# Rounding the expert weights in the DMA, parking shared-expert halves for the slot loop, and regrouping the engines' side work

## The diff under test

- The high parts of the expert blocks 3 to 10 are made by DMAs that POOL issues, from the expert weights in HBM straight into the rounded buffer; ACT makes only those of blocks 0 to 2. The low part of such a block waits for both transfers.
- Three shared steps instead of four run to their end in the pair loop. Steps 3 to 11 write the two halves of their `up` (SiLU of one, copy of the other) into a free part of the raw weight buffer (step 11 into one more) as soon as they are there; seven of them before the slot loop, two in it. Their product, high and low part are made in the slot loop, by DVE and ACT; so POOL's products and its late low parts are gone. One `down` runs before the slot loop, three in it.
- The variance plus epsilon and the shift of layer 1 move from POOL to DVE; the router weights' split moves ahead of the pair loop; layer 1's first `up` comes ahead of the second tile's transposes.
- PE gets 22 instead of 16 warm-up products and three more in each of the first five pair steps.
- The numbering of the late tiles' slots comes ahead of the first slot split on DVE; the late exponents and `find_weights` come later in the slot loop.

```diff
-WARM_UPS = (4, 4, 16)
+WARM_UPS = (4, 4, 22)
+FILLERS = 5
-BY_DVE, BEFORE_SLOTS = 4, 8
-AMONG_SLOTS = {3: 8, 5: 9, 10: 10, 13: 11}
-DOWNS_AMONG_SLOTS = {7: 2, 17: 3}
+CAST = SHARED_TILES + 1
+AT_ONCE, BEFORE_SLOTS = 3, 10
+UPS_AMONG_SLOTS = {2: 10, 4: 11}
+HIDDENS_AMONG_SLOTS = {1: 3, 2: 4, 3: 5, 6: 6, 7: 7, 8: 8, 11: 9, 12: 10, 13: 11}
+DOWNS_AMONG_SLOTS = {5: 1, 10: 2, 15: 3}
+        halves = [w_flat[:, 2 * TG * k:2 * TG * k + 2 * TG] for k in range(TOP * NT * D // (2 * TG))]
+        halves += [f32(c_hi[:, EA - 1, :])]
...
 # POOL
+            def weights_cast(b):
+                pool.dma_start(block_hi(b), w_expert[b - SHARED_TILES]).then_inc(cast_in[b - CAST], 16)
             def weights_lo(b):
-                pool.wait_ge(w_his, 2 * (b + 1))
+                if b < CAST:
+                    pool.wait_ge(w_his, 2 * (b + 1))
+                else:
+                    pool.wait_ge(w_in[b % RAW], 16 * (b // RAW + 1))
+                    pool.wait_ge(cast_in[b - CAST], 16)
-            def product(n):
-                pool.wait_ge(up_copied, n - BY_DVE + 1)
-                pool.tensor_tensor(hb[:, n % 2, :], hb[:, n % 2, :], sg[:, n % 2, :],
-                                   ALU.mult).then_inc(products, 1)
             for j in range(4):
                 gather_x(j)
-            norm(0, 0, 1)
+            scales(0, 0, 1, 1)
             for j in range(4, NT):
                 gather_x(j)
-                norm(0, j - 3, j - 2)
+                scales(0, j - 3, j - 2, j - 2)
+            weights_cast(CAST)
...
+            weights_cast(CAST + 1)
-            for b in range(1, 6):
+            for b in range(2, 6):
                 weights_lo(b)
+                weights_cast(CAST + b)
+            norm_2(0)
+            weights_cast(BLOCKS - 1)
...
-            hidden_lo(3)
-            product(4)
-            hidden_lo(4)
-            product(5)
-            hidden_lo(5)
-            product(6)
-            hidden_lo(6)
             for i in range(FIRST):
                 gather_slots(i)
-            product(7)
-            hidden_lo(7)
...
 # ACT
             def silu(n):
                 act.wait_ge(ups, n + 1)
...
+                    if n == AT_ONCE:
+                        act.wait_ge(w_los, BLOCKS)
+                    act.activation(halves_of(n)[:, 0:TG], up_of("shared", n)[:, 0:TG], ACT.Silu).then_inc(silus, 1)
+                    act.activation(halves_of(n)[:, TG:2 * TG], up_of("shared", n)[:, TG:2 * TG],
+                                   ACT.Copy).then_inc(up_copied, 1)
...
-                if i >= 3 and i + 1 < BLOCKS:
-                    weights_hi(i + 1)
...
+            silu(3)
             silu(4)
-            hidden_hi(4)
-            silu(5)
-            hidden_hi(5)
-            silu(6)
-            silu(7)
-            hidden_hi(6)
-            shared_copy(1)
-            hidden_hi(7)
             exponents(0, EARLY, 0)
-            exponents(EARLY, NT, 1)
+            for n in range(5, BEFORE_SLOTS):
+                silu(n)
...
 # DVE
+            dve.wait_ge(g_in, 16)
+            dve.tensor_copy(g_hl[:, :, 0:EB], g_raw[:, :, :]).then_inc(g_his, 1)
...
                 if i == 0:
+                    norm_stats(0, 5)
+                    norm_shift(4)
...
-                if i == 3:
-                    gate_weights()
...
+            number_slots(EARLY, NT)
             slot_split(0)
-            number_slots(EARLY, NT)
+            number_rows(FIRST, TILES, 1)
             slot_split(1)
-            number_rows(FIRST, TILES, 1)
             late_experts()
...
-                if i in AMONG_SLOTS:
-                    hidden(AMONG_SLOTS[i])
-                if i - 1 in AMONG_SLOTS:
-                    hidden_low(AMONG_SLOTS[i - 1])
+                if i in HIDDENS_AMONG_SLOTS:
+                    hidden(HIDDENS_AMONG_SLOTS[i])
+                if i - 1 in HIDDENS_AMONG_SLOTS:
+                    hidden_low(HIDDENS_AMONG_SLOTS[i - 1])
...
 # PE
             turn_ht(0)
+            pe.wait_ge(c_los, EA)
+            up_a(0)
             turn_ht(1)
...
+                if i < FILLERS:
+                    warm_up(3)
...
-                if i >= WEAVE:
+                if 0 <= i - WEAVE < AT_ONCE:
                     up(i - WEAVE)
...
             gate(2)
             down(0)
             turn_2(LAST)
-            up(4)
+            up(3)
             count(0, EARLY, 0)
             gate(LAST)
-            up(5)
-            up(6)
-            up(7)
-            down(1)
+            for n in range(4, 8):
+                up(n)
             number(0, EARLY, 0)
+            up(8)
             count(EARLY, NT, 1)
+            up(9)
```

More of the change, by code:

```diff
@@ L48 @@
 WEAVE = 9
-BY_DVE, BEFORE_SLOTS = 4, 8
-AMONG_SLOTS = {3: 8, 5: 9, 10: 10, 13: 11}
-DOWNS_AMONG_SLOTS = {7: 2, 17: 3}
+CAST = SHARED_TILES + 1
[3 more added lines that the diff above has]
+DOWNS_AMONG_SLOTS = {5: 1, 10: 2, 15: 3}
 UP_USES = [use for i in range(PAIRS + 2) for use in (("pair", i), ("shared", i - WEAVE))
-           if use[1] in range(PAIRS if use[0] == "pair" else STEPS)]
-UP_USES += [("shared", n) for n in range(PAIRS + 2 - WEAVE, BEFORE_SLOTS)]
-UP_USES += [use for i in range(TILES) for use in (("slot", i), ("shared", AMONG_SLOTS.get(i))) if use[1] is not None]
+           if use[1] in range(PAIRS if use[0] == "pair" else AT_ONCE)]
+UP_USES += [("shared", n) for n in range(AT_ONCE, BEFORE_SLOTS)]
+UP_USES += [use for i in range(TILES) for use in (("slot", i), ("shared", UPS_AMONG_SLOTS.get(i)))
+            if use[1] is not None]
 CONSTS = dict(before=P, iota_r=P, thr=EA + 1, p8=1, tval=NT, tile_m=NT, e_no=EA - 1, pair_no=PAIRS, p_no=1, p_neg=1,
@@ L193, in build @@
         source_row = sb("source_row", [P, TILES], I32)
+        w_flat = w_raw[:, :, :].rearrange("p a n -> p (a n)")
         passed_n = sb("passed_n", [1, TILES])
@@ L207, in build @@
         slot_out = [hm[:, 0, :], hm[:, 1, :], hm[:, 2, :], hid_a[:, 0, :]]
-        w_flat = w_raw[:, :, :].rearrange("p a n -> p (a n)")
         hid_s = w_flat[:, TOP * NT * D:TOP * NT * D + 2 * FB * P].rearrange("p (a n) -> p a n", a=2)
@@ L245, in build @@
         hid_los_dve = sem("hid_los_dve")
-        up_copied, products, shared_copied = sem("up_copied"), sem("products"), sem("shared_copied")
+        up_copied, shared_copied = sem("up_copied"), sem("shared_copied")
+        cast_in = [sem(f"cast_in{b}") for b in range(CAST, BLOCKS)]
         shared_added = sem("shared_added")
@@ L270, in block_lo, with halves_of @@
             return ws_lo[:, b, :] if b < SHARED_TILES else we_lo[:, b - SHARED_TILES, :]
[L272 to L279, removed]
+        def halves_of(n):
+            return halves[n - AT_ONCE]
         def hidden_low_done(eng, n):
-            if n < BEFORE_SLOTS:
+            if n < AT_ONCE:
                 eng.wait_ge(hid_los, n + 1)
             else:
-                eng.wait_ge(hid_los_dve, n - BEFORE_SLOTS + 1)
+                eng.wait_ge(hid_los_dve, n - AT_ONCE + 1)
         def slot_bank_of(i):
@@ L329, in _ @@
             sp.wait_ge(w_los, BLOCKS)
+            sp.wait_ge(hiddens, STEPS)
             results_stand(sp, TILES_0)
@@ L347, in gather_x, with scales, norm_2 @@
                                         bass.IndirectOffsetOnAxis(nat[:, j:j + 1], 0)).then_inc(x_in[j], 16)
[L349 to L355, removed]
+            def scales(layer, a, b, so_far):
+                pool.wait_ge(vars_ready[layer], so_far)
                 pool.tensor_tensor(rstd[:, layer, a:b], var_eps[:, layer, a:b], power[:, a:b],
                                    ALU.pow).then_inc(rstds[layer], 1)
-                pool.wait_ge(rstds[layer], norms[layer])
+            def norm_2(m):
+                a, b = 2 * m, 2 * m + 2
+                pool.wait_ge(moments[1], b)
+                pool.tensor_scalar(var_eps[:, 1, a:b], mv[:, 1, a:b, 1], EPS, None, ALU.add).then_inc(vars_ready[1], 1)
+                scales(1, a, b, m + 1)
+                pool.wait_ge(rstds[1], m + 1)
                 for t in range(a, b):
-                    pool.tensor_scalar(shift[:, layer, t:t + 1], mv[:, layer, t, 0:1], rstd[:, layer, t:t + 1], -1.0,
-                                       ALU.mult, ALU.mult).then_inc(shifts[layer], 1)
-            norms = [0, 0]
+                    pool.tensor_scalar(shift[:, 1, t:t + 1], mv[:, 1, t, 0:1], rstd[:, 1, t:t + 1], -1.0,
+                                       ALU.mult, ALU.mult).then_inc(shifts[1], 1)
+            def weights_cast(b):
+                pool.dma_start(block_hi(b), w_expert[b - SHARED_TILES]).then_inc(cast_in[b - CAST], 16)
             def weights_lo(b):
-                pool.wait_ge(w_his, 2 * (b + 1))
+                if b < CAST:
[3 more added lines that the diff above has]
+                    pool.wait_ge(cast_in[b - CAST], 16)
                 cols = block_cols(b)
@@ L410, in _ @@
                 gather_x(j)
-            norm(0, 0, 1)
+            scales(0, 0, 1, 1)
             for j in range(4, NT):
```

(146 more changed lines are left out.)

## What the kernel has to compute

```python
# T = 1024 tokens, D = 256; EA = 4 experts by token id; EB = 8 routed experts, IB = 176, top 2; shared expert 2*IB
h = layernorm(x)
x = x + where(expert_of(token) == e, (silu(h @ Wg[e].T) * (h @ Wu[e].T)) @ Wd[e].T)   # Wg = Wu = ctx, Wd = ctx
h = layernorm(x)
scores = softmax(h @ gate_w.T);  top_w, top_idx = top_k(scores, 2)
y = sum over e of dense_w[:, e] * ((silu(h @ w1[e].T) * (h @ w3[e].T)) @ w2[e].T)
z = (silu(h @ sw1.T) * (h @ sw3.T)) @ sw2.T
x = x + y + z
```

## Where the time went without the edit

| | before |
|---|---|
| median of 3 runs | 178.66 us (178.15 to 182.24) |
| profiled execution: its time, its span | 178.24 us, 176.4 us |
| granted clock of TensorE, mean | 0.854 |
| PE busy, 38 to 60 us / 60 to 80 / 80 to 92 / 92 to 100 / 100 to 140 | 17.9 / 17.3 / 5.6 / 4.6 / 40.0 us |
| ACT busy in 38 to 60 us | 17.9 us of 22 |
| granted clock, 20 to 38 us / 38 to 60 / 80 to 92 / 92 to 100 / 100 to 160 | 0.59 / 0.89 / 0.78 / 0.66 / 1.00 |
| DMA: bytes, mean rate | 18.06 MB, 102 GB/s |

### One profiled run, no edit

The page is one execution under the profiler, slowest core; times in us unless marked ns, Lnnn a source line. Parts: engine busy times, 40 slices in busy tenths (PEclk is TensorE's granted clock), DMA queues, the critical chain, the costliest instruction groups (busy, mean ns, idle before and its releaser), DMA issues.

```text
span 176.4 us, 3258 instructions
## 1 busy us (share of the span) xinstructions
PE 128.0 (73%) x882; PEld 114.4 (65%) x882; DVE 102.2 (58%) x327; ACT 82.4 (47%) x211; POOL 112.5 (64%) x131
## 2 busy tenths in 40 slices
PE   4991677759739989699216799999999999960000
PEld 1430567659639879599205599999999999940000
DVE  1795336785835766998626845637664526429420
ACT  4682462748876843624103356545565645530000
POOL 1078889995495677925581677777776424466760
PEclk9997555856999999978855999999999999998555
DMA  5963122676334101100030233334433110065630
GB/s 176 375 226 77 36 59 69 224 237 208 118 44 160 59 3 56 62 3 0 30 100 22 59 101 112 98 95 111 108 86 104 65 55 29 8 213 176 216 111 0
DMA packets 8960, 18.06 MB, mean 102 GB/s; under 512 B 1934, under 2 KB 5262, under 8 KB 8944
## 3 DMA queue, kind: packets, MB, share of 16 engines
q1 hardware_dynamic: 5264, 10.10, 17.7%
q0 software_dynamic: 2976, 7.22, 14.0%
q10 hardware_dynamic: 704, 0.55, 1.0%
HBM read 13.66 MB, written 5.11 MB: 106 GB/s over the span
## 4 chain that ended last, share of the span: by engine, by line
PE 52%; POOL 13%; DVE 11%; issue 8%; DMA 7%; ACT 3%; POOLq 1%; DVEq 0%; ACTq 0%
PE up L1240 4%; PE up L1244 4%; PE up L1241 4%; POOL xt L346 4%; PE up L1142 3%; PE up L1148 3%; PE up L1144 3%; PE down_bank L1268 3%; PE down_bank L1272 3%; PE down_bank L1269 3%; DMA w_raw<-result_rows 2%; POOL hn L393 2%; POOL rstd L356 2%; PE logits L1226 2%; DMA xt<-x,nat 2%
## 5 line engine op out<-in xcount | busy, mean ns | idle before, releaser
L393 POOL DMA_INDIRECT hn<-rows,source_row x23 | 22.3, 970 | 11.8 <-issue 5.5
L399 POOL DMA_INDIRECT result_rows<-hm,result_row x18 | 18.1, 1003 | 11.7 <-ACT hm L606 8.0
L368 POOL TENSOR_TENSOR we_lo<-w_raw,we_hi 128x1216 fp32r<-128x1216 f32 x8 | 22.2, 2781 | 0.1
L954 DVE TENSOR_TENSOR w_raw<-up,sg_a 128x176 f32<-128x176 f32 x23 | 7.8, 340 | 19.8 <-ACT sg_a L594 19.8
L1240 PE MATMUL up<-we_hi,ht_hi 128*128 x46 | 15.7, 341 | 0.0
L1241 PE MATMUL up<-we_lo,ht_hi 128*128 x46 | 15.2, 330 | 0.0
L1050 PE MATMUL ht_bank<-ident,hm 128*128 128x128 f32 x22 | 6.4, 387 | 10.8 <-ACT hm L480 9.2
L1142 PE MATMUL up<-h_hi,ws_hi 128*128 128x256 f32 x48 | 13.9, 311 | 0.4 <-DVE hb L886 0.4
L346 POOL DMA_INDIRECT xt<-x,nat x8 | 8.3, 1040 | 9.2 <-DVE nat L663 7.6
L1268 PE MATMUL down_bank<-we_hi,hidt_hi 128*128 x46 | 13.4, 314 | 1.0 <-ACT hm L606 1.0
L594 ACT ACTIVATE sg_a<-up 128x176 f32<-128x176 f32 x23 | 7.3, 318 | 13.2 <-PE up L1244 13.2
(11 more groups left out here) (194 smaller groups left out, 450.6 us busy)
## 6 DMA issues: line engine op xcount, KB each, us to landing
w_raw<-w_expert SPq DMA_DIRECT2D x8, 608.0 KB, 4.8
w_raw<-result_rows SPq DMA_DIRECT2D x4, 384.0 KB, 4.4
w_raw<-w_shared SPq DMA_DIRECT2D x3, 384.0 KB, 5.7
hn<-ctx_t SPq DMA_DIRECT2D x4, 256.0 KB, 4.0
rows<-hn SPq DMA_DIRECT2D x4, 256.0 KB, 3.2
hn<-rows,source_row POOLq DMA_INDIRECT x23, 2.8
result_rows<-hm,result_row POOLq DMA_INDIRECT x18, 2.6
w_raw<-result_rows SPq DMA_DIRECT2D x1, 256.0 KB, 3.1
```

The source lines that it names most:

```text
L368: pool.tensor_tensor(block_lo(b), w_raw[:, b % RAW, 0:cols], f32(block_hi(b)), ALU.subtract).then_inc(w_los, 1)
L393: pool.indirect_dma_start(slot_in[:, i % SLOT_INS, :], None, rows2, bass.IndirectOffsetOnAxis(source_row[:, i:i + 1].bitcast(U32), 0)).the ...
L399: pool.indirect_dma_start(result_rows, bass.IndirectOffsetOnAxis(result_row[:, i:i + 1].bitcast(U32), 0), slot_out[i % SLOT_OUTS], None, b ...
```

## Expected

Three stretches were taken to follow one another: pair loop, routing chain, slot loop with PE always busy. Gains of 6 + 3.5 + 0.4, about 10 us, took 178.7 to 169 us, 8 times in 10 between 162 and 176.

## On the chip

Change in run time: -4.2%.

The changed kernel takes 171.62 us (median of 4 runs, 169.53 to 173.14), the kernel before in the same comparison 178.62 us. The ratio is 0.958, with a 95% interval of 0.947 to 0.969: 7 us faster. The execution that left the profile took 173.14 us, so the trace shows the slow end of the range: its span is 171.2 us, 5.2 us less than before, and where the quicker executions save the rest is not seen.

A forecast was written before the change was run, and what follows sets the result against it.

The forecast's parts named there:

- 6 in the pair loop: First layer's pair loop with weight preparation, to about 70 us: 6 us gained after 2 us back for issues, traffic and filler.
- 3.5 in the routing: Routing chain, to about 99 us: 3 us from DVE's filled wait for ACT's slot copy, 0.5 us from PE.
- 0.4 in the slot loop: Slot loop, to 155 us: 1.4 us gained on PE, 1 us back for shared steps on DVE and ACT.
- PE's clock: Routing: two more shared steps in PE's wait of 5.1 us may hold its clock, 0.5 us gained.
- The first mechanism: Routing: no POOL product delays ACT's first slot copy, for which DVE waited 4.0 us; with late-tile numbering, 3 us.
- ACT's rounding copies on the DMA: Pair loop: ACT's copies of expert weights, 0.70 us each, go to DMA; of 11 us only 3 counted as path.
- The prediction's way to a slower kernel: Pair loop: late or costly rounding transfers delay lower parts, holding ACT, PE and routing about 15 us: 184 us; slower 0.07.
- The split of the router weights: Pair loop: two DVE casts of 1.3 and 2.7 us move before the loop, where DVE waits for tokens.
- Gathers of x: Pair loop: they come quicker as two of three POOL operations between them go to DVE, 1 us gained.
- The term of the `down`: Slot loop: two ups leave, one down of as many matmuls enters; at 1.4 us a step, 1.4 us gained.
- The extra shared steps on DVE and ACT: Slot loop: five more shared steps, 0.8 and 0.4 us each, in slots of 2.12 us, cost 1 us back.

## Afterwards

### Why the time came out within the forecast, and where the sum was wrong

The forecast was 169 us with a range of 162 to 176, faster by a sum of about 10 us: 6 in the pair loop, 3.5 in the routing, 0.4 in the slot loop. The measured gain is 7.0 us, 5.2 us in the profiled executions, and there it lies elsewhere: 1.2 us in all that comes before the routing, 4.3 in the routing, nothing in the slot loop and the tail. That the total came near is in part luck: what the pair loop failed to give was within the range.

**Main cause: the routing.** From the count of the first choices to the first slot product the kernel before needs 19.16 us and the changed one 14.91, 4.3 us less. The six kernels of this study that keep this part of the change need 14.6 to 14.9 us, whatever was done to the pair loop; the two without it need 19.1 to 19.2. The prediction expected 3 us because POOL's last product no longer holds ACT's first slot copy, and because DVE numbers the late tiles where it waited before, and 0.5 us for PE's clock. The first mechanism is in the traces but is worth less: from DVE's `source_row` to the first slot product it is 9.4 us before and 7.5 now, 1.8 us. The larger part, 2.4 us, lies ahead of it and had no term of its own: DVE waits for numbers that PE makes only after its queued shared-expert products, and of these a `down` (2.0 us) left and the rest ran at full clock (four `up`s in 5.7 us, before three in 5.8 us at a mean granted clock of 0.71). DVE's twelve `one_row` operations became 1.5 us shorter too, but ended before PE's products in both kernels. No run undid these parts one by one; their split is read from traces, not shown.

**The failed step: ACT's rounding copies on the DMA, counted as 3 us gained.** They cost time. With ACT making the copies again and everything else changed, the kernel took 168.17 us instead of 171.62, 3.4 us by the medians, with intervals that overlap a little. With the router weights' split (the rounding of the gate's weights into a high and a low part) put back into the loop in both, it is 171.53 us with ACT's copies and 178.98 with the transfers, ratios of 0.963 and 1.005 to the kernel before, well clear of each other. ACT had been busy 17.9 of 22 us, and that was read as its being the limit. With the other changes in, POOL is: each transfer takes 0.56 to 0.63 us of its time, six of the seven stand before layer 2's first norm, and ACT and PE wait in program order for that norm. PE stood from 40 to 44 us and then worked 8 us at 1.2 GHz. Moving that norm ahead of one block of low parts gave 2.3 us back by the medians (169.33 us) and brought the count 3.6 us forward. The prediction's way to a slower kernel named the right engine but the wrong wait: POOL's low parts were all done at 67.6 us, and it was the norms queued among them that held the loop.

**A term that nobody counted: the last norm.** The change also moved the last block's low part on POOL (2.8 us) ahead of the norm of the last two tiles. Its moments lay ready for 3.1 us when POOL came to it, and ACT stood 6.0 us; before, POOL waited for the moments there. The traces of the changed kernel and of the five built on it show the same wait (5.96 to 5.98 us), and the chain of waits runs through it, so about 3 us before the count seem to hang on it. This is an estimate from the rows; no run put that low part back.

**The split of the router weights, counted as up to 4 us.** The size depends on what surrounds it. Moved early in the kernel before, it gives 0.7 us, within the measurement's uncertainty; there DVE then waits 7.0 us for ACT, which still has its copies. Without the transfers, but with the rest of the change, it is worth 3.4 us (171.53 to 168.17), with them 7.4 us (178.98 to 171.62), since there one cast of 16 columns waited 10.68 us for POOL's run of low parts and issues. The chain of waits before had shown 4 us on the path, and a chain does not say what stands close behind.

**Gathers of x, counted as 1 us.** The last one is issued at 19.85 instead of 23.04 us, 3.2 us earlier. That, with the split out of the loop and the full clock from 24 to 40 us (0.61 on average before), brought the pair loop to its eighth step some 9 us earlier (ACT was ready for layer 2's norm at 38.3 us; before, at 47.4). The two waits for norms and the low clock took nearly all of this back: the count comes 1.2 us earlier.

**Slot loop, counted as 0.4 us.** From the first slot's `up` to the last slot's it took 57.6 us before and 57.3 now. The term of the `down` was mis-sized: it has 18 products, not as many as an `up`, and costs 2.1 us, so the PE work that left is 2 x 1.4 - 2.1 = 0.7 us; of this the first three slots took back 0.4 us (5.7 us from the first slot's products to the third's, 5.3 before). The extra shared steps on DVE and ACT, for which 1 us was set aside, cost nothing visible: slots without shared PE work still take 2.12 us.

**The chip, behind it.** That DVE's operations waited for POOL's is told by the rows: the cast ended within 0.05 us of a POOL operation's end. The Trainium skill, page "SBUF — State Buffer", section "Who interferes with whom", says that DVE and GpSimd share a port pair under an exclusive lock. DVE needs it for casts in a mode that uses both ports, and for operations with two SBUF inputs while GpSimd reads SBUF; whoever comes first keeps it for a whole instruction, and the other blocks fully. The trace agrees for the split without transfers, where the subtraction lasted 2.71 us beside a low part of about 2.8; a wait over four POOL operations and the issues between them, as with the transfers, is not what the section describes.

### What to carry to other kernels

Before work is moved off a busy engine, follow what the receiving engine does in program order: here 0.6 us a transfer on POOL delayed a small norm behind it, and that cost more than taking some 10 us of copies (14 of 0.70 us) off ACT gave. The same goes for moving one block's low part ahead of a norm: look at when each input is ready. A time gained on an operation counts only if nothing else ends later: `one_row` became 1.5 us shorter beside a longer queue on PE. A row of a few columns that lasts microseconds on DVE is a wait for POOL; put it where POOL is quiet. Price a change by stretches between marks that all variants have, and test a term both alone and with the rest, since the same two operations were worth 0.7, 3.4 and 7.4 us here.

### What the runs showed of the hardware that was not expected

A DVE cast of 128 x 16 elements, 0.17 us alone, lasted 10.68 us while POOL alternated low parts (2.75 us) and transfer issues (0.56 us). When POOL ran low parts back to back without issues, the same cast took 1.32 us in the kernel before and 0.19 in the one with ACT's copies and the late split, and the subtraction behind it 2.67 and 2.71 us: one POOL operation each at most. After a gap of 4.8 us on PE the granted clock was 0.51 and 0.50 in the next two stretches of 4 us, with PE busy 3.19 and 4.00 us of them. A gap of 2.1 us was followed by the same in one kernel (norm of layer 2 one block earlier), and one of 2.2 us by no fall in another (ACT making the high parts), where the clock stayed at 1.00.
